# A four-layer convolution network: gathers under every later image, one LSTM chain per image instead of pairs

## The chip, the cores and the metric

The kernel runs on one core of one Trainium2 chip. The time is the device time of one launch in microseconds. One launch computes the whole network for a batch of four images of 32 channels and 96 by 96 pixels.

## The reference

Four layers are applied in turn, each added to its input, and each after a normalisation of every channel of every image (32 groups of one channel).

```python
x = x + attention(_gn(x))   # windows of 8x8 queries, 14x14 keys (halo 3), 4 heads of 8
x = x + lstm(_gn(x))        # along the image's last axis, 96 steps, hidden 128, then linear to 32
x = x + deformable(_gn(x))  # 3x3: offsets and masks by a convolution, 4 corners gathered
                            # at computed places, weighted, then a 3x3 convolution
x = x + block(_gn(x))       # each 8x8 block b becomes M b M^T
```

The LSTM of one image runs over 96 rows as 96 independent sequences:

```python
def step(carry, xg):
    h, c = carry
    g = xg + h @ W_hh.T
    i, f, gg, o = jnp.split(g, 4, axis=-1)
    c = jax.nn.sigmoid(f) * c + jax.nn.sigmoid(i) * jnp.tanh(gg)
    h = jax.nn.sigmoid(o) * jnp.tanh(c)
    return ((h, c), h)
```

The deformable layer needs, for every pixel and each of nine taps, four neighbouring pixels at a place known only when the offsets are.

## The kernel before

All four images lie in SBUF (`x`), each as 4 strips of 24 rows by 32 channels on 128 partitions. Five engines each run a list of instructions written out by hand, and meet at semaphores. The lists have the same stages.

**Stages of an image.** `attention(p)` goes through 24 unit groups (`NU`), each with score products (line 1391), a maximum on DVE (956), turned scores (1405), an exponential on ScalarE (658) and sums (1422). Its keys and queries are split into bfloat16 parts, stored to HBM and loaded back in stacks by SP's queue (lines 421 to 446). `lstm(pair)` runs two images at once, 96 steps. `prepare(p)` turns the image into a table in HBM (`sample_table`, 1602, 762, 1185), computes offsets in three chunks (`NCH`, 1613), and on DVE the gather indices and weights (`pixel_math`, index at 1241). `transform(p)` is the last layer.

**Gathers.** An image's gathers are 72 units; a unit is 128 pixels with nine taps. GpSimd issues nine indirect DMAs a unit (line 575) into one of six slots of `got` (`RING`), as soon as the chunk's index is there (571) and DVE has consumed the unit six before (572). DVE's `unit` (869) multiplies by the weights (875), adds twice (877, 880) and transposes (884); every three units PE convolves (`convolve`, 1305, line 1312: nine taps, 18 passes), and every two such groups DVE adds the rows to the image (`add_rows`, 886) and records statistics for the last layer.

**When DVE takes a unit.** DVE and PE have points in their lists (`point`, 894 and 1315): 78 in an attention, 96 in an LSTM (one a step), 10 in a preparation, 4 in a transform. `DUE`, computed by `due_units` (122), says how many units must be done at each point; the counts are spread evenly over a stage. DVE waits at the point for what has not been gathered. The order of stages is: attention 0, attention 1, LSTM of images 0 and 1, preparation 0, attention 2 (47 units), preparation 1 (8), attention 3 (46), LSTM of images 2 and 3 (29), preparation 2 (8), 13 points, transforms 0 and 1, preparation 3, transform 2, 58 more units under 66 points, transform 3.

**The two LSTMs.** Images 0 and 1 run as two interleaved chains (lines 1490 to 1502): each step of each chain has four products of `whh` with the last hidden state (`hist`), a tanh of g, one sigmoid over i, f and o (742), on DVE `prod`, `gc` (1151, 1155), a tanh (745) and `hist` (1157). A chain has two PSUM banks, g and i in one. Images 2 and 3 run as one joint chain with products 192 wide (lines 1518 to 1531), a PSUM bank for each gate. The input part of the gates is computed for two steps at once by 12 bfloat16 products.

## Time and profile before

| | us |
|---|---|
| median of 3 runs | 5191.02 |
| lowest, highest | 5170.79, 5208.35 |
| profiled execution | 5204.93 |
| span of the profile | 5202.8 |
| mean granted TensorE clock | 0.65 |

The busy shares of the span in 40 equal slices of 130 us, in tenths, and the granted clock of TensorE in tenths:

```profile
PE   5878788555554455445446666224102100200102
PEld 4656688343333333333234444123001100200101
DVE  4757555444433453444344444414321421321322
ACT  3545444222111112211122222001000000000000
POOL 1000000455555546565634445657677577577574
PEclk9968899756666655655568887556555555555555
```

PE is TensorE's products, PEld its weight loads (one beside each product), POOL is GpSimd, SP is SyncE, whose queue issues loads and stores. A line of an answer by stretches gives, for each engine, its busy time and the number of its instructions in that stretch. "Remote" as a releaser is something that the profile doesn't show. Stages are cut at the ScalarE square root of each stage's normalisation (line 598), the first four at 28.95, 294.11, 561.46 and 924.37 us.

### The profile page before, as it was taken

Reading aid. Unit: us, or ns where it says so; the run is one execution under the profiler, and the core shown is the slowest. Engines: PE = TensorE matmul, PEld = TensorE weight load, DVE = VectorE, ACT = ScalarE, POOL = GpSimd, SP = SyncE. Lnnn points to the kernel's source line nnn. Section 1 sums busy time; section 2 is a strip of 40 time slices with the busy share of each in tenths; the row PEclk is TensorE's granted clock in tenths of the full one; section 3 lists DMA queues with packets and bytes.
Section 4 is the critical chain, followed back from the end, with each engine's and each line's share of the span. In section 5 each row is a group of like instructions: output and inputs, shape, how many; then the busy total and the mean of one; then the engine's idle time right before and its main releaser. Section 6 shows DMA issues by size and latency. Waiting matters only on the chain.

```text
span 5202.8 us, 48495 instructions
## 1 busy us (share of the span) xinstructions
PE 2299.8 (44%) x17800; PEld 1740.4 (33%) x17800; DVE 2085.3 (40%) x3941; ACT 954.3 (18%) x2070; POOL 2588.0 (50%) x2614
## 2 busy tenths in 40 slices
PE   5878788555554455445446666224102100200102
PEld 4656688343333333333234444123001100200101
DVE  4757555444433453444344444414321421321322
ACT  3545444222111112211122222001000000000000
POOL 1000000455555546565634445657677577577574
PEclk9968899756666655655568887556555555555555
DMA  5535200243322233333121112113111111111121
GB/s 187 154 120 154 68 6 1 83 140 93 91 83 57 87 102 94 85 91 90 47 70 52 33 32 89 43 57 98 45 52 49 37 51 49 46 51 50 36 53 41
DMA packets 192240, 373.08 MB, mean 72 GB/s; under 512 B 58990, under 2 KB 88942, under 8 KB 191998
## 3 DMA queue, kind: packets, MB, share of 16 engines
q0 software_dynamic: 82944, 170.04, 12.5%
q1 hardware_dynamic: 106676, 197.94, 12.4%
q8 instruction: 142, 2.33, 0.2%
q10 hardware_dynamic: 2384, 2.00, 0.1%
q14 instruction: 94, 0.77, 0.1%
HBM read 264.55 MB, written 104.33 MB: 71 GB/s over the span
## 4 chain that ended last, share of the span: by engine, by line
another core or an unknown queue 34%; PE 20%; DVE 14%; issue 14%; POOL 9%; ACT 3%; DMA 1%; SPq 0%; DVEq 0%; POOLq 0%; ACTq 0%
POOL got L575 9%; DVE got L875 2%; PE gates L1502 2%; PE gates L1531 2%; PE bank L1312 2%; DVE mx L956 2%; PE bank L1422 2%; PE bank L1361 1%; PE bank L1613 1%; PE gates L1391 1%; DVE red L877 1%; PE gates L1405 1%; DVE samp L880 1%; ACT sig L731 1%
## 5 line engine op out<-in xcount | busy, mean ns | idle before, releaser
L575 POOL DMA_INDIRECT got<-sample_table,index x2592 | 2574.6, 993 | 2539.7 <-DVE index L1241 920.3
L1312 PE MATMUL bank<-turned,wout 128*128 128x96 f32 x1728 | 358.7, 386 | 1354.5 <-issue 724.2
L1312 PEld LDWEIGHTS bank<-turned,wout 128*128 128x128 f32 x1728 | 337.5, 295 | 1382.3 <-issue 852.5
L875 DVE TENSOR_TENSOR got<-got,weight 128x1152 f32<-128x1152 f32 x288 | 388.2, 1348 | 524.9 <-DMA got<-sample_table,index 524.5
L956 DVE TENSOR_REDUCE mx<-gates 128x2 f32<-128x392 f32 x576 | 298.7, 556 | 629.7 <-remote 357.9
L1422 PE MATMUL bank<-pt,v 98*18 98x128 f32 x4608 | 276.0, 339 | 210.9 <-issue 197.4
L884 DVE STREAM_TRANSPOSE turned<-samp 128x288 f32<-128x288 f32 x288 | 137.7, 478 | 523.7 <-remote 432.3
L658 ACT ACTIVATE pt<-gates 98x512 f32<-98x512 f32 x384 | 219.1, 594 | 566.0 <-remote 290.3
L1391 PE MATMUL gates<-kst,qst 96*128 96x196 bf16 x1152 | 204.1, 302 | 117.2 <-DVE mx L956 63.2
L598 ACT ACTIVATE std<-bank,eps 128x1 f32<-128x1 f32 x16 | 4.2, 261 | 1315.5 <-PE bank L1302 805.5
L1531 PE MATMUL gates<-hist,whh 128*128 128x192 f32 x760 | 185.2, 399 | 132.9 <-DVE hist L1148 116.8
L1422 PEld LDWEIGHTS bank<-pt,v 98*18 98x18 f32 x4608 | 132.9, 113 | 297.2 <-issue 264.9
L1502 PE MATMUL gates<-hist,whh 128*128 128x96 f32 x1520 | 208.1, 283 | 36.7 <-DVE hist L1157 36.7
L877 DVE TENSOR_TENSOR red<-got 128x576 f32<-128x576 f32 x288 | 218.2, 758 | 9.9
L1405 PE MATMUL gates<-qst,kst 98*98 98x128 bf16 x1536 | 181.9, 259 | 82.0 <-issue 57.6
L1531 PEld LDWEIGHTS gates<-hist,whh 128*128 128x128 f32 x760 | 158.8, 236 | 157.1 <-DVE hist L1148 134.3
L1613 PE MATMUL bank<-near,cw 128*128 128x384 f32 x432 | 172.2, 540 | 85.5 <-issue 84.8
L1502 PEld LDWEIGHTS gates<-hist,whh 128*128 128x128 f32 x1520 | 187.4, 194 | 52.4 <-DVE hist L1157 47.0
L1405 PEld LDWEIGHTS gates<-qst,kst 98*98 98x98 bf16 x1536 | 150.4, 157 | 97.1 <-issue 66.9
L1361 PE MATMUL bank<-osb,hrows 128*32 128x192 f32 x1536 | 131.9, 423 | 106.3 <-issue 68.9
L1391 PEld LDWEIGHTS gates<-kst,qst 96*128 96x128 bf16 x1152 | 101.6, 113 | 217.8 <-issue 108.4
L658 ACT ACTIVATE pt<-bank 98x512 f32<-98x512 f32 x192 | 114.2, 595 | 264.7 <-remote 188.5
(150 smaller groups left out, 3581.6 us busy)
## 6 DMA issues: line engine op xcount, KB each, us to landing
kst<-k_parts SPq DMA_DIRECT2D x96, 441.0 KB
got<-sample_table,index POOLq DMA_INDIRECT x2592
qst<-q_parts SPq DMA_DIRECT2D x96, 288.0 KB
k_parts<-kp SPq DMA_DIRECT2D x24, 882.0 KB
k_parts<-kp SPq DMA_DIRECT2D x24, 588.0 KB
q_parts<-qp SPq DMA_DIRECT2D x24, 576.0 KB
sample_table<-tab SPq DMA_DIRECT2D x8, 1568.0 KB
q_parts<-qp SPq DMA_DIRECT2D x24, 384.0 KB
```

What stands on the lines that cost most here:

```text
L575: pool.indirect_dma_start(out=got[:, uu % RING, n, :], out_offset=None, in_=tables[p], in_offset=bass.IndirectOffsetOnAxis(ap=at, axis=0)) ...
L658: act.activation(pt[:, n % PSLOTS].rearrange("p a c n -> p (a c n)"), st_ps[n % SLOTS][0:HKEYS, :], ACT.Exp).then_inc(exp_done, 1)
L875: dve.tensor_tensor(corners, corners, w, ALU.mult).then_inc(weighted, 1)
L877: dve.tensor_tensor(red[:, :, :], got[:, slot, :, 0:2 * C], got[:, slot, :, 2 * C:4 * C], ALU.add).then_inc(reduced, 1)
L956: dve.tensor_reduce(mx[:, U % 2, j // 3, 2 * (j % 3):2 * (j % 3) + 2], s_ps[j % 2][:, 0:2 * KEYS].rearrange("p (k n) -> p k n", n=KEYS), A ...
L1312: mm = pe.matmul(out_ps[n % 2][:, at:at + GN], wout[:, tap, :], turned[:, k % 2, tap, :], start=(tap == 0), stop=(tap == NTAP - 1))
L1391: mm = pe.matmul(s_ps[j % 2][:, KEYS * k:KEYS * (k + 1)], qst[0:ROWS, U % KR, j // 3, blk].rearrange("p s q -> p (s q)"), kst[0:ROWS, U % ...
L1405: mm = pe.matmul(st_ps[n % SLOTS][0:HKEYS, at:at + P], kst[0:ROWS + 2, U % KR, pair, blk, HKEYS * chunk:HKEYS * (chunk + 1)], qst[0:ROWS + ...
L1422: mm = pe.matmul(pv_ps[at:at + 2 * (D + 1), 2 * QS * s:2 * QS * (s + 1)], v[:, G % 2, 2 * (2 * s + k) + chunk, j, 2 * pair:2 * pair + 2, : ...
L1502: mm = pe.matmul(gate(a, n)[:, h:h + W], whh[:, w], hist[:, a, (t - 1) % HIST, :], start=False, stop=True, skip_group_check=True)
L1531: mm = pe.matmul(gates_all[:, at:at + 2 * W], whh[:, HID * g:HID * (g + 1)], hist[:, :, (t - 1) % HIST, :], start=False, stop=True, skip_g ...
L1613: mm = pe.matmul(off_ps[half][:, 0:CH // 2 * BLK], cw[:, tap, :], near[:, top:top + MROWS // 2, tap % 3:tap % 3 + W], start=(tap == 0), st ...
```

## The change

Every image now has its own LSTM, a single chain of 96 steps, and the stages come image by image. Attention, LSTM and preparation of image p hold the points at which the gathers of image p-1 are consumed: 28, 31 and 7 units for p = 1, then 29, 32 and 11, and 29, 32 and 11. All four transforms come at the end with the last 78 units. In the LSTM, each gate has its own PSUM bank, i and f get a sigmoid and a semaphore of their own, and o another; the input products wait for o's sigmoid. The queue of SP and the lists of the other engines follow the same order. `x_parts`, `xs`, `xn`, `part`, `sig` and the others lose the dimension over two images, so the store of a chunk of `part` must be done before the next chunk is computed. The statistics of the last layer get a tile for all four images. The memsets of the attention's edges, the load of the ones rows and the fill of `v` come for each image instead of three times.

```diff
-    stages = ((2 * (6 + 3 * NU) + W + PREP_POINTS, 0),
-              (6 + 3 * NU, 47), (PREP_POINTS, 55),
-              (6 + 3 * NU, 101), (W, 130), (PREP_POINTS, 138),
-              (REST[0], 138 + REST[0]), (NT + 1, 153), (NT + 1, 156), (TABLE_POINTS, 160), (2, 162), (REST[1], 162 + REST[1]), (2, 171),
-              (REST[2], 171 + REST[2]), (2, 196), (REST[3], 196 + REST[3]), (NT + 1, 230), (REST[4] - FLUSH, B * UNITS), (FLUSH, B * UNITS))
+    stages = [(6 + 3 * NU + W + PREP_POINTS, 0)]
+    for p in range(1, B):
+        stages += [(6 + 3 * NU, ATTENDED[p]), (W, STEPPED[p]), (PREP_POINTS, PREPARED[p])]
+    stages += [(NT + 1, SHARED[0]), (NT + 1, SHARED[1]), (REST[0], SHARED[1] + REST[0]), (NT + 1, SHARED[2]),
+               (REST[1] - FLUSH, B * UNITS), (FLUSH, B * UNITS)]
...
-REST = (13, 7, 23, 30, 58 + FLUSH)
...
+ATTENDED = (0, 28, 95, 167)
+STEPPED = (0, 59, 127, 199)
+PREPARED = (0, 66, 138, 210)
+SHARED = (213, 216, 230)
+REST = (10, 58 + FLUSH)
...
+        gate = [bank[1 + n][:, 0:2 * W] for n in range(4)]
+        lin_ps = bank[5][:, 0:LIN * R]
...
(scalar engine, a step)
+                    act.wait_ge(g_done, tt + 1)
+                    wait(act, prods_done, tt)
+                    act.activation(gc[:, 0, :], gate[0][:, h:h + W], ACT.Tanh)
+                    act.wait_ge(if_done, tt + 1)
+                    act.activation(sig[:, 0:2, :], gates_all[:, 512:1536].rearrange("p (g m) -> p g m", g=2)[:, :, h:h + W],
+                                   ACT.Sigmoid).then_inc(if_act, 1)
+                    act.wait_ge(o_done, tt + 1)
+                    wait(act, hid_done, tt)
+                    act.activation(sig[:, 2, :], gate[3][:, h:h + W], ACT.Sigmoid).then_inc(o_act, 1)
+                    act.wait_ge(cell_done, tt + 1)
+                    act.activation(tcell[:, :], gc[:, 1, :], ACT.Tanh).then_inc(tanh_done, 1)
...
(vector engine)
+                    if k >= 1:
+                        dve.wait_ge(parts_out, 16 * n)
...
+                    dve.wait_ge(o_act, tt + 1)
+                    dve.wait_ge(tanh_done, tt + 1)
+                    dve.tensor_tensor(hist[:, t % HIST, :], sig[:, 2, :], tcell[:, :], ALU.mult).then_inc(hid_done, 1)
...
(tensor engine)
+                    wait(pe, o_act, W * p + first)
+                    xin = xs[:, :, first:first + 2, :].rearrange("p j t f -> p t j f")
+                    for n, g in enumerate((2, 0, 1, 3)):
+                        w = slice(HID * g, HID * (g + 1))
+                        pe.matmul(gate[n], wa[:, w], xin, start=True, stop=False, skip_group_check=True)
+                        pe.matmul(gate[n], wb[:, w], xin, start=False, stop=False, skip_group_check=True)
+                        mm = pe.matmul(gate[n], bw[0:96, w], ones[0:96, :], start=False, stop=(first == 0), skip_group_check=True)
...
+                    for n, g in enumerate((2, 0, 1, 3)):
+                        mm = pe.matmul(gate[n][:, h:h + W], whh[:, HID * g:HID * (g + 1)], hist[:, (t - 1) % HIST, :], start=False, stop=True,
+                                       skip_group_check=True)
+                        if n != 1:
+                            mm.then_inc((g_done, None, if_done, o_done)[n], 1)
...
(all engines)
-            attention(0)
-            attention(1)
-            lstm(0)
-            prepare(0)
-            attention(2)
-            prepare(1)
-            attention(3)
-            lstm(1)
-            prepare(2)
-            points(REST[0])
+            for p in range(B):
+                attention(p)
+                lstm(p)
+                prepare(p)
             transform(0)
             transform(1)
-            prepare(3)
-            points(REST[3])
+            points(REST[0])
             transform(2)
-            points(REST[4])
+            points(REST[1])
             transform(3)
```

## Rows read from the trace of the kernel before

**Rows 1.** The page: busy time of each engine, share of the span, instructions

```profile
PE 2299.8 (44%) x17800; PEld 1740.4 (33%) x17800; DVE 2085.3 (40%) x3941; ACT 954.3 (18%) x2070; POOL 2588.0 (50%) x2614
```

**Rows 2.** Stages: window, us, busy us (count) per engine, PE clock, DMA, GB/s

```profile
29.00:294.00 265.00, 207.84 (x2716) 156.95 (x2716) 167.92 (x320) 133.85 (x250) 8.22 (x11) 0.92 0.46 137
294.00:561.00 267.00, 213.97 (x2716) 160.78 (x2716) 163.15 (x314) 133.36 (x249) 0.00 (x0) 0.76 0.46 137
561.00:924.00 363.00, 308.64 (x2874) 285.28 (x2874) 200.78 (x651) 172.63 (x597) 0.00 (x0) 0.96 0.09 25
924.00:989.00 65.00, 45.35 (x167) 29.26 (x167) 41.94 (x94) 18.04 (x31) 23.74 (x24) 0.84 0.37 120
989.00:1775.00 786.00, 386.55 (x2988) 259.13 (x2988) 308.14 (x516) 137.23 (x250) 451.76 (x454) 0.59 0.30 85
1775.00:1890.00 115.00, 65.91 (x222) 43.15 (x221) 66.26 (x128) 18.39 (x32) 63.74 (x62) 0.69 0.29 88
1890.00:2626.00 736.00, 353.31 (x2985) 254.00 (x2985) 305.26 (x514) 137.26 (x250) 422.45 (x424) 0.58 0.32 88
2626.00:3180.00 554.00, 345.14 (x1622) 246.90 (x1622) 242.83 (x490) 142.76 (x310) 247.28 (x256) 0.81 0.17 47
...
4066.00:5174.00 1108.00, 134.15 (x613) 126.62 (x614) 286.61 (x408) 5.73 (x10) 778.77 (x783) 0.51 0.18 48
```

**Rows 3.** Gathers grouped by line: busy us, mean ns, idle before and its releasers

```profile
L575 POOL DMA_INDIRECT got<-sample_table,index x2592 | 2574.6, 993 | 2539.7 <-DVE index L1241 920.3 <-DVE red L877 851.4 <-issue 768.0
```

**Rows 4.** DVE's line 875, one a unit, in the last stage

```profile
4066.00:5174.00 1108.00, 122.73 (x92) 0.51 0.18 48
```

**Rows 5.** Six-us slices through a burst of gathers in the fourth attention

```profile
2047.00:2053.00 6.00, 4.46 (x39) 2.65 (x39) 5.86 (x12) 3.23 (x9) 4.85 (x4) 0.50 0.38 87
2053.00:2059.00 6.00, 6.00 (x55) 5.18 (x57) 5.90 (x10) 2.14 (x4) 4.72 (x4) 0.50 0.56 187
...
2065.00:2071.00 6.00, 2.97 (x11) 2.05 (x11) 0.00 (x0) 0.00 (x0) 4.48 (x6) 0.60 0.21 53
...
2077.00:2083.00 6.00, 1.48 (x4) 1.37 (x5) 0.00 (x0) 0.00 (x0) 4.30 (x5) 0.50 0.21 51
2085.00:2091.00 6.00, 5.26 (x65) 3.41 (x65) 4.14 (x8) 2.38 (x5) 0.00 (x0) 0.58 0.02 4
```

**Rows 6.** Timeline of the joint LSTM: start, us, instruction, idle before

```profile
2997.64 1.49 PE L1531 MATMUL gates<-hist,whh 128*128 128x192 f32 x8
...
3003.45 0.33 ACT L728 ACTIVATE gc<-gates 128x192 f32<-128x192 f32 x1 [6.54 <-remote]
```

**Rows 7.** Timeline of the pair LSTM, one chain from products to products

```profile
703.60 0.25 PE L1490 MATMUL gates<-xs,wa 128*128 128x192 bf16 x1
...
704.61 2.08 PE L1502 MATMUL gates<-hist,whh 128*128 128x96 f32 x16
...
705.70 0.41 ACT L742 ACTIVATE sig<-gates 128x288 f32<-128x288 f32 x1 [0.20 <-PE gates L1502]
706.14 0.36 DVE L1151 TENSOR_TENSOR prod<-sig,gc 128x192 f32<-128x192 f32 x1 [0.64 <-ACT sig L742]
...
706.83 0.28 ACT L745 ACTIVATE tcell<-gc 128x96 f32<-128x96 f32 x1 [0.72 <-DVE gc L1155]
...
707.14 0.26 DVE L1157 TENSOR_TENSOR hist<-sig,tcell 128x96 f32<-128x96 f32 x1 [0.35 <-ACT tcell L745]
...
707.46 0.46 PE L1502 MATMUL gates<-hist,whh 128*128 128x96 f32 x2 [0.77 <-DVE hist L1157]
```

**Rows 8.** Timeline of the tail: a wait of DVE, and a convolution

```profile
4916.40 0.48 DVE L884 STREAM_TRANSPOSE turned<-samp 128x288 f32<-128x288 f32 x1 [39.22 <-remote]
...
4917.27 4.13 PE L1312 MATMUL bank<-turned,wout 128*128 128x96 f32 x18 [84.63 <-DVE x L890]
```

**Rows 9.** ScalarE: first and last tanh of the joint LSTM

```profile
2643.84 0.33 ACT L728 ACTIVATE gc<-gates 128x192 f32<-128x192 f32 x1 [1.03 <-PE gates L1520]
...
3171.97 0.36 ACT L735 ACTIVATE tcell<-gc 128x192 f32<-128x192 f32 x1 [1.02 <-DVE gc L1146]
```

More of the change, by code:

```diff
@@ L1171, in lstm @@
+                        if t == at + 4:
+                            last_part(k)
                     point()
-                if JOINT[pair]:
-                    add_linear_joint(W // LIN - 1)
-                for a in range(0 if JOINT[pair] else 2):
-                    add_linear(W // LIN - 1, a)
+                add_linear(W // LIN - 1)
             def prepare(p):
@@ L1205, in prepare @@
                     point()
-                    if p == B - 1 and m < NCH - 1:
-                        points(REST[1 + m])
             def pixel_math(p, m):
@@ L1538, in linear_joint, with linear @@
-                def linear_joint(g):
-                    for a in range(2):
-                        wait(pe, lin_added[a], W // LIN * pair + g)
+                        if n != 1:
+                            mm.then_inc((g_done, None, if_done, o_done)[n], 1)
+                def linear(g):
+                    wait(pe, lin_added, W // LIN * p + g)
                     at = LIN * g % HIST
                     for j in range(J):
-                        mm = pe.matmul(lin_joint[C * j:C * (j + 1), :], wlin[:, :], hist[:, :, at:at + LIN, R * j:R * (j + 1)],
-                                       start=True, stop=True)
-                    mm.then_inc(lin_done[0], 1)
@@ L1547, in linear @@
[L1547 to L1557 removed]
+                        mm = pe.matmul(lin_ps[C * j:C * (j + 1), :], wlin[:, :], hist[:, at:at + LIN, R * j:R * (j + 1)], start=True, stop=True)
@@ L1575, in lstm @@
[L1575 to L1586 removed]
+                pe.wait_ge(bias_ones, p + 1)
@@ L1587, in lstm @@
+                pe.wait_ge(steps_in, 32 * (p + 1))
+                inputs(0)
+                for t in range(W):
+                    if t > 0:
+                        recurrence(t)
+                    if t % 2 == 1 and t + 1 < W:
+                        inputs(t + 1)
+                    if t % LIN == 0 and t > 0:
+                        linear(t // LIN - 1)
                     point()
-                for a in range(2):
-                    pe.wait_ge(hid_done[a], W * (pair + 1))
-                    linear(a, W // LIN - 1)
+                pe.wait_ge(hid_done, W * (p + 1))
```

425 lines of the change are left out of this document (126 added, 299 removed).

## The prediction

> **What bounds the kernel now.** I first read the busy shares [rows 1]: no engine is above half busy, so the time is a sequence of stages, each with its own limit. GpSimd is empty for the first eighteen hundredths of the span and then never free again for long: its work is 2592 indirect gathers, nine for each of the 288 units. Cut by stage [rows 2], two attentions (265 and 267 us) and the pair LSTM (363) run before the first gather is issued in the window 924 to 989. At the other end stand 1108 us, 4066 to 5174, with 778.77 us of GpSimd against 286.61 of DVE and 134.15 of PE.
>
> The gather group's own row [rows 3] gives the floor: 2574.6 us busy and 768.0 us of short pauses between issues are 3342.6 us for 288 units, **11.6 us a unit**. The rest of GpSimd's idle time behind its start is 851.4 us, waiting for a buffer of the ring of six to come free (it waits for DVE's `red`). So span = first gather (about 958: the 24 issues before 989 are 31 us) + 3343 + 851 + about 50. A change helps if it starts the gathers earlier, or shrinks that 851.
>
> Where do the 851 lie? The third attention takes 786 us and issues 454/9 = 50.4 units, the fourth 736 us and 424/9 = 47.1 [rows 2]. Attention alone takes 266. So a unit under attention costs (786-266)/50.4 = 10.3 and (736-266)/47.1 = 10.0 us: almost what it costs alone. The slices of one burst of gathers show why [rows 5]: PE takes 57 weight loads in 6 us, later 11, then 5, while DVE and ACT do nothing, and 65 as soon as GpSimd stops. Under a long burst attention stands still. Under the joint LSTM it differs: 554 us for 96 steps with 29 units, PE 1622 weight loads instead of 2985. There a burst is one unit long, and only now and then everything waits for its end [rows 6]: PE's eight products at 2997.64 are followed by ScalarE's tanh only at 3003.45, 4.3 us after their last.
>
> **The change, part by part.** The profiled span is 5202.8 us; its run took 5204.93, 14 above the median 5191.02. I sum the span by stages and carry the difference over.
>
> *First attention*: unchanged, 29 + 265 = 294.
>
> *One chain for one image.* A step of a chain in the pair LSTM, from [rows 7]: products at 704.61 to sigmoid 705.70 is 1.09 us; then 0.44 to `prod`, 0.69 over `gc` to tanh, 0.31 to `hist`, 0.32 to the next products: 2.85. A pass is 2.08/16 = 0.13 us. The edit lets the sigmoid of i and f start after six passes instead of eight (-0.26) and cuts it from 288 to 192 columns (-0.08 by 0.41 against the 0.33 of a tanh over 192 [rows 6]): 2.51. The output gate's sigmoid fits beside `prod`. The input products wait for it now; twelve at 0.083 us (they fill PE from 703.60 to the 704.61 of the next products) take 1.0 us from 1.45 on and end as the next products may start. The second chain hid nothing else, so cover is gone: what PE loses is now on the chain. At half clock passes take 0.23 (4.13/18, a convolution of the tail, granted clock 0.51 [rows 2, 8]); the step becomes about 3.1, with inputs 4.3. Granted clock was 0.96 in the pair LSTM, PE 308.64 of 363 us busy, and 0.81 in the joint one, 345.14 of 554 [rows 2]. The single chain leaves PE idle like the latter, so 38% of the time at 1.2 GHz: 1/(0.62/2.51+0.38/3.7) = 2.9 us, 278 for 96 steps. Ends: all at 2.4 GHz 241, all at 1.2 GHz 355. Around the steps lie 22 us: 554 less the 528 between the joint LSTM's first and last tanh [rows 9] is 26, and one of its two combines is saved, about 4. Together 300 without gathers.
> The row says that clock follows what PE did before. The Trainium skill (TensorE: Matmul & The Clock Gate, Part 1) says that the throttled state is the default and activity releases it; if that kept a half-idle PE at half clock throughout, the steps would take the 355 end, and the sum would be about 105 us longer (77, and 0.3 a unit for 95 units).
>
> *First preparation* stays 65: 294+300+65 = 659. First gather at about 628 instead of 958: **330 us earlier**.
>
> *Three attentions with 28, 29 and 29 units* instead of two with 47 and 46. POOL also fills the ring in the first, 31.3 issued. The price of a unit is at most the 10.1 above. Its lower bound is from the first slices of the burst: in 12 us of gathers PE takes 39+57 = 96 weight loads where free attention takes 2716/265 = 10.2 per us, 123; that is 2.6 us lost, some 2 of restart (the fast slice begins 2 us behind the slow one) and half of the unit's 3.1 us of DVE work (286.61/92 in the tail, [rows 2, 4]), about 6 in all. With 28 units in 78 points, 2988/28 = 107 loads lie between units, about as many as one burst lets through, so bursts stay one or two units long; also, between the two attentions 3.3 more units cost 50 us, 15 each, so the price rises with density. I take **8**: 266+31.3*8 = 516, and 266+29*8 = 498 twice. SP's extra ones-rows load and two fills an image are hidden by the statistics at the start, as in attention 2.
>
> *Three LSTMs with 31, 32 and 32 units.* A PE budget of 1622 loads is 52 a unit. GpSimd needs 11.6 us a unit: floor. Behind it the chain: 278/31 = 9 plus 2.6 (3.1 us of DVE work and a third of a 2 to 4 us convolution, of which the chain's ACT and PE parts hide half to a third) is 11.6 too. So slots come free as fast as gathers fill them and bursts merge, two or three units long. Three units are 34.8 us, in which PE gets some 130 loads by [rows 5], of 156; the other 26 at 5 per us are 5, and 2 of restart: 14 a unit. Two units with the hole that the joint LSTM has [rows 6], taken after some 50 loads (14 a step): 23.2 us, then 50 at 5 per us and 2: 17 to 18. Between 11.6 and 17 I take **13.8**: 22+31*13.8 = 450, 22+32*13.8 = 464 twice. whh and wlin are loaded four times instead of twice, under the casts, which takes nothing; columns(1) now waits for the store before it, some 3 us within the 22.
>
> *Preparations* with 7, 11 and 11 units: 115 with 8 now [rows 2]; 11 are 11*11.6 = 128. So 105, 130, 130. The separate statistics tile costs nothing: nothing waits for it.
>
> *Tail.* The last 92 units take 1108 us, 12.04 each [rows 2, 4]; it contains holes of 39 us in which DVE waits for a convolution [rows 8]. Now 78 are left instead of 150: 78*12.04 = 939, and the last transform's 29. Transforms 0 to 2 lie beside them. Output stores of all images go last in SP's queue; those of 0 to 2 land under gathers.
>
> Sum: 659+516+450+105+498+464+130+498+464+130+939+29 = **4882**, 321 under the span. 5191-321 = **4870 us**.
>
> **Rivals.** (a) *Gathers hide fully in the LSTM.* For it: joint LSTM bursts rarely stall. Against: it is slower, 2.9 loads per us instead of 5. Then 11.6 (+22): 382, 393, 393, 210 less: 4660. The Trainium skill (Runtime: NRT & Kernel Launch, Instruction fetch mechanics) has instruction supply run by itself and mostly hidden, which would give PE no reason to slow; by it this rival, and the trace's slices speak against it. (b) *Attention's price stays 10.1*, as two attentions show: +66+61+61, 5058. (c) *Slower: the fast single chain behaves like attention.* PE's products crawl while GpSimd issues, so nothing overlaps: 300+31*10.1 = 613, then 623 twice, and attention at 10.1: 4870+481+188 = 5539. It decides from a unit price in the LSTM of 13.8+321/95 = 17.2 on (15.2 with (b)). For it: [rows 5], and bursts merge. Against: [rows 6] stalls only 4 us. (d) *The order changes nothing*: would need the 330 us of the earlier start given back in idle GpSimd, price 17 in the LSTM and 8 in attention: 5174.
>
> **Numbers.** Forecast 45%, (a) 15%, (b) 22%, (c) 10%, (d) 8%. 80% range: from just above (a), 4700, to above (b) and (d), 5220. A measurement of this kernel tells about 1% from no change. Below 5139 lie the forecast, (a) and most of (b): 0.77. Within 1% (part of (b), (d)): 0.10. Above 5243: (c) and the edge of (d), 0.13.
>
> **What would show it.** First gather near 630; attention 2 to 4 at 500 to 520; LSTM windows at 450 to 465 with bursts of two or three units and a granted clock near 0.8; GpSimd's wait for `red` near 860 in spite of the earlier start; 940 for the last 78 units. Wrong, if the first LSTM is above 340 (clock), if a loaded LSTM is above 550, or if attention is above 560.

## The result, and the profile after

The kernel after takes **5298.9 us** (median of 10 runs, 5262.6 to 5316.4), the kernel before 5195.6 us in the same comparison: ratio 1.019, 95% interval 1.016 to 1.022. It is slower, by 1.9%; I had forecast 4870 us, 6% faster, and a range that ended at 5220. The profiled run spans 5293.3 us.

Here are its stages in order, cut at the same square root (now line 586): attention 1 and LSTM 1, preparation 1, then attention, LSTM and preparation of images 2, 3 and 4, and the tail. Columns as in [rows 2].

```profile
29.00:289.00 260.00, 207.49 (x2716) 156.77 (x2716) 165.12 (x315) 134.36 (x252) 8.32 (x11) 0.92 0.48 141
289.00:631.00 342.00, 250.65 (x1436) 219.92 (x1436) 101.34 (x326) 112.55 (x396) 0.00 (x0) 0.64 0.05 14
631.00:696.00 65.00, 45.40 (x166) 29.16 (x166) 42.26 (x97) 18.29 (x33) 23.91 (x24) 0.84 0.36 116
696.00:1264.00 568.00, 321.45 (x2878) 226.96 (x2878) 249.26 (x432) 137.51 (x250) 273.80 (x282) 0.63 0.35 97
1264.00:1783.00 519.00, 300.78 (x1616) 267.30 (x1616) 194.49 (x463) 110.70 (x397) 266.57 (x273) 0.59 0.17 44
1783.00:1889.00 106.00, 57.51 (x202) 38.70 (x202) 62.87 (x123) 18.17 (x31) 60.27 (x60) 0.73 0.30 92
1889.00:2443.00 554.00, 318.71 (x2896) 227.67 (x2896) 253.30 (x440) 137.42 (x250) 261.56 (x271) 0.62 0.35 98
2443.00:2967.00 524.00, 302.87 (x1634) 269.48 (x1634) 196.51 (x465) 111.62 (x397) 274.64 (x283) 0.59 0.17 45
2967.00:3109.00 142.00, 66.76 (x220) 41.80 (x220) 75.48 (x144) 18.17 (x31) 90.44 (x89) 0.64 0.28 84
3109.00:3662.00 553.00, 337.26 (x2896) 239.27 (x2896) 254.09 (x440) 136.59 (x250) 271.26 (x278) 0.60 0.35 100
3662.00:4177.00 515.00, 308.42 (x1634) 274.69 (x1634) 196.92 (x466) 111.62 (x396) 274.88 (x283) 0.58 0.17 45
4177.00:4308.00 131.00, 64.70 (x220) 41.95 (x220) 72.63 (x133) 18.57 (x31) 88.52 (x86) 0.67 0.30 89
4308.00:5275.00 967.00, 150.04 (x660) 138.73 (x660) 255.49 (x377) 17.25 (x31) 660.59 (x668) 0.51 0.18 49
```

Against [rows 2]: the four LSTMs take 342 + 519 + 524 + 515 = 1900 us, the pair and the joint one took 363 + 554 = 917: **983 more**. The four attentions take 260 + 568 + 554 + 553 = 1935 instead of 265 + 267 + 786 + 736 = 2054: 119 less. Everything else (preparations, tail, the 29 at the start) takes 1458 instead of 2232: 774 less. Together +90, the difference of the spans (5293.3 against 5202.8). So the earlier start and the shorter tail came as meant, and the LSTMs ate them.

The gathers' group says the same from GpSimd's side (compare [rows 3]):

```profile
L563 POOL DMA_INDIRECT got<-sample_table,index x2592 | 2546.4, 982 | 2657.3 <-DVE red L846 1258.1 <-issue 772.4 <-DVE index L1170 626.8
```

GpSimd starts 293 us earlier (`index` 626.8 instead of 920.3), and its wait for `red` grows from 851.4 to 1258.1, by 407. What it gained at the front it gives back waiting for a free buffer while the serial stages are late.

Where are they late? In an LSTM, the timeline shows it best. This is one step of the second LSTM at the end of a run of two units (columns: start, us, engine, line, instruction, idle before it and its releaser):

```profile
1484.99 0.33 ACT L714 ACTIVATE sig<-gates 128x192 f32<-128x192 f32 x1 [1.18 <-remote]
1485.35 0.36 DVE L1087 TENSOR_TENSOR prod<-sig,gc 128x192 f32<-128x192 f32 x1 [2.96 <-ACT sig L714]
1485.75 0.26 DVE L1091 TENSOR_TENSOR gc<-prod 128x96 f32<-128x96 f32 x1
...
1487.10 0.25 ACT L718 ACTIVATE sig<-gates 128x96 f32<-128x96 f32 x1 [1.78 <-remote]
...
1487.63 0.26 DVE L1094 TENSOR_TENSOR hist<-sig,tcell 128x96 f32<-128x96 f32 x1 [1.62 <-ACT sig L718]
...
1489.30 1.91 PE L1416 MATMUL gates<-hist,whh 128*128 128x96 f32 x8
...
1492.15 0.94 POOL L563 DMA_INDIRECT got<-sample_table,index  x1 [0.30 <-issue]
1495.58 0.25 ACT L712 ACTIVATE gc<-gates 128x96 f32<-128x96 f32 x1 [8.06 <-remote]
```

TensorE's eight passes (four products of two passes each) end at 1491.2. ScalarE's tanh, which waits for the second of them, begins at 1495.58, 2.5 us after the last gather ends (1492.15 + 0.94); until then everything stands. The step before had its late handoffs from TensorE to ScalarE too (1.78 us idle before the sigmoid at 1487.10). The handoffs from ScalarE to VectorE and within VectorE are prompt (sigmoid ends at 1485.32, `prod` starts at 1485.35 and ends at 1485.71, `gc` starts at 1485.75). Call a run a row of gathers with less than 0.6 us between them. Taken over the three loaded LSTMs, the sigmoid of i and f starts 0.04 us (median) behind the end of its product if that end lies in the first 8 us of a run, 2.8 us if it lies between 8 and 12, and 4.4 us later in a run; `hist` behind its tanh stays at 0.10 throughout. Slices of 4 us through another run of gathers, 1373.3 to 1396.2, show how it builds up:

```profile
1374.00:1378.00 4.00, 2.02 (x8) 1.78 (x8) 1.08 (x5) 1.40 (x5) 3.08 (x4) 0.50 0.19 49
1378.00:1382.00 4.00, 3.49 (x18) 3.18 (x19) 1.50 (x5) 1.12 (x4) 2.89 (x4) 0.50 0.18 49
1382.00:1386.00 4.00, 2.34 (x12) 2.08 (x10) 2.46 (x4) 0.25 (x1) 3.29 (x3) 0.50 0.19 49
1386.00:1390.00 4.00, 1.67 (x8) 1.67 (x8) 0.88 (x3) 1.00 (x4) 2.94 (x4) 0.50 0.19 49
1390.00:1394.00 4.00, 0.36 (x2) 0.11 (x1) 0.61 (x2) 0.33 (x1) 2.93 (x4) 0.50 0.19 49
1394.00:1398.00 4.00, 3.06 (x18) 2.95 (x19) 0.26 (x1) 0.42 (x2) 1.85 (x2) 0.50 0.21 52
```

PE's products are 26 in the first 8 us, 20 in the next 8, 2 in the slice after them, and 18 as the run ends.

"Remote" in these rows means that no instruction ends shortly before the signal. The trace does record when each semaphore is raised, and this tells which of the two engines is late. TensorE's signal for the tanh of 1495.58 is recorded at 1495.56, 5.6 us behind the end of its pass (a modelled end, 1489.94); those for the two sigmoids come at 1495.62 and 1495.66. Wherever the sigmoid of i and f was late in the three loaded LSTMs, it started 0.02 us (median) behind TensorE's signal. Of 757 recorded signals of these products 34% come more than 0.5 us behind the product's end, the latest 10.1 us, while all 1717 of ScalarE's in the whole run come 0.01 us behind their instruction. In the first LSTM no signal of TensorE is late. So ScalarE isn't held up: what comes late is the completion of TensorE's products.

The first LSTM, which has no gathers, has its own surprise. A step in the middle of it:

```profile
500.21 0.26 DVE L1094 TENSOR_TENSOR hist<-sig,tcell 128x96 f32<-128x96 f32 x1 [0.42 <-ACT tcell L720]
...
500.53 1.78 PEld L1416 LDWEIGHTS gates<-hist,whh 128*128 128x128 f32 x8 [1.60 <-DVE hist L1094]
500.53 2.02 PE L1416 MATMUL gates<-hist,whh 128*128 128x96 f32 x8 [1.36 <-DVE hist L1094]
...
501.31 0.25 ACT L712 ACTIVATE gc<-gates 128x96 f32<-128x96 f32 x1 [1.20 <-PE gates L1416]
502.16 0.33 ACT L714 ACTIVATE sig<-gates 128x192 f32<-128x192 f32 x1 [0.60 <-PE gates L1416]
502.52 0.36 DVE L1087 TENSOR_TENSOR prod<-sig,gc 128x192 f32<-128x192 f32 x1 [1.72 <-ACT sig L714]
...
503.60 0.26 DVE L1094 TENSOR_TENSOR hist<-sig,tcell 128x96 f32<-128x96 f32 x1 [0.42 <-ACT tcell L720]
```

From `hist` to `hist` this step takes 3.39 us, and the eight passes take 2.02 us to their end: TensorE is at 1.2 GHz. The 95 steps take 3.42 us on average, not my 2.9. They are of three kinds: 28 take 2.69 us, at full clock; the others are at half clock for all or some of their passes and take about 3.38 or, where input products stand in the way, mostly 4.15. The granted clock of this stage is 0.64 (the row from 289 in the first fence), not the 0.81 that I took over from the joint LSTM.

### The profile page after: what moved, and what is told of

The parts are those of the page before. It is cut to its first block and busy times, and to the rows that moved or that the text cites. A ratio compares the mean times of both kernels' runs of the same rounds, so it can differ in the third digit from the quotient of the medians.

```text
span 5293.3 us, 53002 instructions
## 1 busy us (share of the span) xinstructions
PE 2743.1 (52%) x19232; PEld 2182.4 (41%) x19232; DVE 2127.7 (40%) x4233; ACT 1089.5 (21%) x2749; POOL 2559.8 (48%) x2614
## 3 DMA queue, kind: packets, MB, share of 16 engines
q8 instruction: 153, 2.51, 0.2%
## 5 line engine op out<-in xcount | busy, mean ns | idle before, releaser
L563 POOL DMA_INDIRECT got<-sample_table,index x2592 | 2546.4, 982 | 2657.3 <-DVE red L846 1258.1
L1416 PE MATMUL gates<-hist,whh 128*128 128x96 f32 x3040 | 672.3, 394 | 440.7 <-DVE hist L1094 368.4
L1416 PEld LDWEIGHTS gates<-hist,whh 128*128 128x128 f32 x3040 | 612.5, 299 | 504.9 <-DVE hist L1094 422.5
L1234 PE MATMUL bank<-turned,wout 128*128 128x96 f32 x1728 | 341.2, 380 | 686.5 <-issue 241.2
L1087 DVE TENSOR_TENSOR prod<-sig,gc 128x192 f32<-128x192 f32 x384 | 135.3, 352 | 958.8 <-ACT sig L714 684.5
L1406 PE MATMUL gates<-xs,wa 128*128 128x192 bf16 x768 | 266.8, 347 | 269.6 <-ACT sig L718 161.5
L1408 PE MATMUL gates<-ones,bw 96*128 96x192 bf16 x768 | 272.6, 355 | 0.0
L1407 PE MATMUL gates<-xs,wb 128*128 128x192 bf16 x768 | 271.8, 354 | 0.0
L712 ACT ACTIVATE gc<-gates 128x96 f32<-128x96 f32 x384 | 96.4, 251 | 840.2 <-PE gates L1416 443.1
L1406 PEld LDWEIGHTS gates<-xs,wa 128*128 128x128 bf16 x768 | 103.5, 135 | 314.1 <-ACT sig L718 178.5
```

The lines of the kernel that those rows point to most:

```text
L563: pool.indirect_dma_start(out=got[:, uu % RING, n, :], out_offset=None, in_=tables[p], in_offset=bass.IndirectOffsetOnAxis(ap=at, axis=0)) ...
L1234: mm = pe.matmul(out_ps[n % 2][:, at:at + GN], wout[:, tap, :], turned[:, k % 2, tap, :], start=(tap == 0), stop=(tap == NTAP - 1))
L1406: pe.matmul(gate[n], wa[:, w], xin, start=True, stop=False, skip_group_check=True)
L1407: pe.matmul(gate[n], wb[:, w], xin, start=False, stop=False, skip_group_check=True)
L1408: mm = pe.matmul(gate[n], bw[0:96, w], ones[0:96, :], start=False, stop=(first == 0), skip_group_check=True)
L1416: mm = pe.matmul(gate[n][:, h:h + W], whh[:, HID * g:HID * (g + 1)], hist[:, (t - 1) % HIST, :], start=False, stop=True, skip_group_check= ...
```

## The experiments

Each ratio is against the kernel before, run beside it. The groups e1 to e4, e5 to e8, e9 to e12, e13 to e16, and e17 with e18 ran on different chips, and the kernel before took 5245, 5232, 5192, 5234 and 5179 us beside them; its third attention, 786 us above, takes 798 in e2 and 799 in e7, where nothing in it was changed. So differences of 1 to 2% between groups are not read. Stages are read as above; "issued" is the number of gathers in the stage divided by nine.

**e1, no gathers.** In GpSimd's loop

```diff
+            then(pool.memset(got[:, :, :, :].rearrange("p r n c -> p (r n c)"), 0.0))
...
-                    for n in range(NTAP):
-                        ...
-                        pool.indirect_dma_start(...).then_inc(gathered[uu % RING], 16)
+                    pool.sem_inc(gathered[uu % RING], 16 * NTAP)
```

> The kernel after, with the 2592 gathers left out: GpSimd only reports them as landed, VectorE, TensorE and ScalarE do all the rest on a constant. It shows what the stages cost without GpSimd, with VectorE's work on the units still in them. Theory A (the gathers' bursts are what makes attention and LSTM long): attention 2 to 4 take 260 us and the 3.1 us of VectorE work a unit only partly beside them, 260 to 310 each instead of 554 to 568; the LSTMs fall from 515 to 524 to about 342 plus 31 times 0.5 to 2.6, 360 to 420. Theory B (VectorE's work in the chain and TensorE's clock make the LSTM long, the gathers little): the LSTMs stay at 450 or more. Total by A about 2400 to 2700 us.

3448 us. Attention 3, and the last LSTM:

```profile
1497.00:1825.00 328.00, 246.70 (x2897) 192.74 (x2897) 250.24 (x441) 135.46 (x251) 0.00 (x0) 0.74 0.37 112
2641.00:3039.00 398.00, 282.27 (x1634) 249.48 (x1634) 195.26 (x463) 111.92 (x395) 0.00 (x0) 0.66 0.05 12
```

Theory A, by the stages. An LSTM with 31 units of VectorE's work and no gathers takes 392 to 399 us, so VectorE's share is (398-342)/31 = 1.8 us a unit, and the gathers' share of the 515 to 524 is another 4. Attention: 325, 328 and 333, 2.1 to 2.4 for VectorE and 7.1 to 7.8 for the gathers; that is 15 to 23 us above the 310 at which my range ended. The total is 750 us above the 2700 at which its range ended: I had summed it wrong, since the lower ends of my own stages with the 695 us before them already make 2555, without preparations and tail.

**e2, the joint chain alone.** In the kernel before, `JOINT = (True, True)`.

> The kernel before, with its joint chain (one chain that computes two images in wider instructions) in the first LSTM too, where no gather runs. It gives the joint chain's own time, and so what 29 units cost in the second one (554 us). Theory A (a unit costs 5 to 6 us in an LSTM of either kind): 554 less 29 times 5.5, about 395. Theory B (the joint chain hides its units, 1 to 2 us each): 500 to 525.

1.023 (1.019 to 1.028). The joint LSTM without gathers takes

```profile
554.00:1035.00 481.00, 315.68 (x1436) 218.30 (x1436) 154.05 (x356) 142.92 (x308) 0.00 (x0) 0.82 0.07 19
```

481 us, so the 29 units cost the joint LSTM (554-481)/29 = 2.5 us each, between the theories' numbers, nearer B: if VectorE's share is 1.8 here too, almost nothing is left for the gathers. And **two images cost 481 us jointly or 363 as a pair, but 2*342 = 684 one by one**: four images are 1368 against 844, 524 us more of serial work before any gather. Of the 983 us that the LSTMs grew by, the other 459 are units: 1900-1368 = 532 now, 554-481 = 73 before.

**e3, an uneven spread.** `ATTENDED`, `STEPPED`, `PREPARED` to (0, 24, 67, 162), (0, 44, 112, 192), (0, 52, 122, 202).

> The kernel after with its units spread unevenly: attentions 2, 3, 4 with 24, 15 and 40 units (28, 29, 29 before the edit), LSTMs 2, 3, 4 with 20, 45 and 30 (31, 32, 32). If a unit has one price in each stage (9.8 us in attention, 5.6 in the LSTM): attentions of 260 + 9.8 a unit, about 530 (27 issued), 410, 650; LSTMs of 454, 590, 510. If the price rises with density, because bursts merge (the reason I gave for 8 us): attention 3 under 380 and attention 4 over 700; the LSTM with 45 units over 650, the one with 20 under 420.

1.043 (1.038 to 1.048). LSTM 2, attention 3, LSTM 3, attention 4:

```profile
1228.00:1671.00 443.00, 292.10 (x1563) 258.36 (x1563) 161.01 (x414) 110.86 (x397) 165.78 (x174) 0.60 0.14 37
1789.00:2212.00 423.00, 272.90 (x2806) 201.84 (x2806) 211.45 (x379) 135.18 (x250) 140.10 (x146) 0.69 0.37 110
2212.00:2908.00 696.00, 315.11 (x1706) 278.57 (x1706) 237.30 (x520) 110.02 (x396) 403.24 (x405) 0.58 0.17 45
3056.00:3730.00 674.00, 349.48 (x2950) 243.31 (x2950) 287.63 (x487) 137.51 (x249) 361.98 (x364) 0.60 0.32 90
```

Attention: 16.2 and 40.4 issued cost 10.1 and 10.2 each over 260 (attention 2, 27.3 in 531 us: 9.9). **The price is the same at low and at high density**; my 8 was wrong at each load tried. LSTM: 19.3 and 45.0 issued cost 5.2 and 7.9 over 342 (LSTM 4, 29.3 in 529: 6.4), rising as the bursts, all 20 of one unit in LSTM 2, merge in LSTM 3 into 15 runs of two to five units, most of them three.

**e4, TensorE kept busy.** In every second step of the chain

```diff
                     if t % 2 == 1 and t + 1 < W:
                         inputs(t + 1)
+                    elif t + 1 < W:
+                        for _ in range(4):
+                            pe.matmul(misc_ps[:, 0:512], wa[:, 0:HID], wa[:, 0:512], start=True, stop=True)
```

> The kernel after with four products of 512 bfloat16 columns into an unused bank in every second LSTM step, while the chain waits for ScalarE and VectorE; their result is not used. In the first LSTM after, the granted clock is 0.64 and a step takes 3.38 us, a pass 0.214. Theory A (TensorE loses its clock in the single chain because it idles, and this is what the first LSTM's 342 us are over my 300): the clock there rises above 0.85 and the first LSTM takes 270 to 290 us; each loaded LSTM gains 30 to 60; in all 100 to 250 us less. Theory B (the idle share doesn't set the clock here, or the products stand in the way): the first LSTM stays at 335 or more.

1.016 (1.012 to 1.021), so no gain on the whole over after's 1.019, where I had expected 100 to 250 us. The first LSTM:

```profile
295.00:569.00 274.00, 213.23 (x1606) 156.25 (x1630) 101.39 (x326) 105.69 (x396) 0.00 (x0) 0.97 0.07 18
```

342 became 274 and the granted clock 0.64 became 0.97: theory A holds there. But the loaded LSTMs, each of which I had expected 30 to 60 us shorter, grew from 519, 524 and 515 to 537, 549 and 538 although their clock rose too (0.59 to 0.72). Under long bursts the clock doesn't set the time.

**e5, breaks between gathers.** The spread of e3, and behind the fifth and ninth gather of a unit

```diff
+                        if n in (4, 8) and uu < PREPARED[-1]:
+                            for _ in range(5):
+                                idles += 1
+                                pool.memset(idle[:, :], 0.0).then_inc(idle_step, 1)
+                                pool.wait_ge(idle_step, idles)
```

> The uneven spread of e3 (attentions 27, 16 and 40 units issued, LSTMs 19, 45, 29), and GpSimd fills a small unused tile for about 2.8 us after the fifth and after the ninth gather of each of the first 202 units, so that no run of gathers is longer than about 6.5 us; a unit takes GpSimd about 17 us. Theory A (TensorE and ScalarE get only a limited number of instructions through while gathers are issued without a break, and a short break restores them): the LSTM with 19 units falls from 443 to 375 to 395 us, the attention with 16 from 423 to 300 to 340, the attention with 27 from 531 to about 460; the stages with 45 and 40 units are bound by GpSimd, about 770 and 690. Theory B (each gather costs its own share wherever it stands): all stages stay within 15 us of e3 or grow, the LSTM with 19 units at 440 to 460, the attention with 16 at 420 or more.

1.039 (1.035 to 1.044). Attention 2, LSTM 2, attention 3:

```profile
711.00:1132.00 421.00, 270.63 (x2842) 203.53 (x2842) 236.87 (x416) 135.21 (x250) 333.84 (x444) 0.69 0.42 120
1132.00:1511.00 379.00, 269.88 (x1563) 237.74 (x1563) 161.43 (x414) 111.94 (x397) 299.07 (x394) 0.65 0.17 45
1631.00:1992.00 361.00, 260.37 (x2806) 195.36 (x2806) 211.52 (x380) 135.39 (x250) 285.21 (x375) 0.73 0.46 134
```

The LSTM falls from 443 to **379 us with 20.9 units issued: 342 + 20.9*1.8 = 380**, which is VectorE's share and nothing for the gathers. Attention falls from 531 and 423 to 421 and 361, where GpSimd itself needs 23.1 and 19.6 times 17, 393 and 333. Where many units stand, GpSimd is the bound (LSTM 3: 718, with 40.3 issued). Theory A for the LSTM; for attention it holds by direction, with 361 us where I had expected 300 to 340. The whole gains nothing clear (1.039 for e3's 1.043).

**e6, a quarter of the bytes.** Rows of 128 bytes, as many as before, from other places of the table: what is computed from them is not the samples, and `got` is cleared once as in e1.

```diff
-                            out=got[:, uu % RING, n, :], out_offset=None, in_=tables[p],
+                            out=got[:, uu % RING, n, 0:C], out_offset=None, in_=tables[p].rearrange("t (k c) -> (t k) c", c=C),
```

> The kernel after with rows of 128 bytes in the gathers instead of 512, from other places of the table: the number of gathers, rows and issues is the same, the bytes are a quarter; what is computed from them is not the samples. Theory A (issuing is what stands in the way of the other engines): attentions 2 to 4 stay at 545 to 570 us, LSTMs at 505 to 525, the tail at 12 us a unit, total within 1% of after. Theory B (the bytes in flight slow the others): attentions fall below 480, LSTMs below 460.

1.026 (1.021 to 1.031), 0.7% over after. Attention 583, 548, 561, LSTMs 529, 549, 542: nothing shorter by more than 6 us. It isn't the bytes. (The number of rows and of issues is the same, so it says nothing of these.)

**e7, more units under the joint LSTM.** In the kernel before:

```diff
-              (6 + 3 * NU, 101), (W, 130), (PREP_POINTS, 138),
+              (6 + 3 * NU, 101), (W, 143), (NCH + 2, 144), (PREP_POINTS - NCH - 2, 149),
```

> The kernel before with 42 instead of 29 units under its joint LSTM, 14 fewer in pure gather stages behind; nothing else moved. A unit costs the joint LSTM 2.4 us (550 us with 28.4 units, 481 with none) and the tail 12. Theory A (the joint chain sends few products a microsecond and so hides its units as long as bursts stay single): the joint LSTM takes 481 + 42 * 2.5 to 4, 585 to 650 us, and the whole 60 to 130 us less than before, 1 to 2.5%. Theory B (POOL's bursts merge there too, and each unit more costs its 11.6 us): 700 us or more for the LSTM, no gain.

1.007 (1.005 to 1.010). The joint LSTM takes 702 us with 37.0 issued, against 550 with 28.4: 17 to 18 us for each one more. Its bursts had all been one unit long (29 of them, 34 products in each by the median, what the chain asks for: 1436/481*11.2 = 33); now 10 of 21 are two, three or four long. Theory B. That cheap 2.5 us a unit holds only while bursts stay single.

**e8, one sigmoid.** i, f and o in one activation behind all passes.

> The kernel after with one part undone: one sigmoid over i, f and o behind all eight passes, instead of one for i and f behind six and one for o. My step price had 0.34 us for it at full clock; at the half clock that the first LSTM shows (a pass 0.214) it is 0.43 + 0.08 = 0.5 a step. Theory A (the chain's length is on the path): the first LSTM grows from 342 by 35 to 50 us; the loaded LSTMs by less, 0 to 30, since there the end of a burst sets the time. Theory B (input products or the clock set the step): no change in the first LSTM.

1.034 (1.029 to 1.038). The first LSTM takes 378 instead of 342 (0.38 us a step), the loaded ones 531, 534 and 548 instead of 519, 524 and 515. Theory A, at the lower end of its range; the split is worth about the 0.34 us that I gave it.

**e9 to e12, fewer units, with and without breaks.** 15, 17, 17 units under attention and 22 under each LSTM, the rest in stages of gathers alone. `PAUSE` clearings behind gathers 5 and 9, for units issued under attention or LSTM: none, 5, 2, and 5 with the idle products of e4.

```diff
+                        if n in BREAKS and any(a <= uu - RING < b for a, b in PACED):
+                            for _ in range(PAUSE):
+                                ...
```

> The kernel after with fewer units under the serial stages, no breaks in the gathers: 15, 17 and 17 under attentions 2 to 4 (28, 29, 29 after), 22 under each LSTM (31, 32, 32); the rest stands in stages of gathers alone (4, 22 and 22 units between LSTM and preparation, the others in the tail). Control of the next two. By e3's prices: the LSTMs 342 + 22 * 5.3 = 455 to 460, attentions 260 + 17 * 9.9 = 425 to 430, pure stages 12 a unit. All in all each unit moved out of attention saves 10 and costs 12, out of an LSTM saves 6 to 7 and costs 12: 80 to 250 us longer than after (1 to 5%).

> As e9, and GpSimd clears a small unused tile five times (2.8 us) behind the fifth and the ninth gather of each unit that is issued under an attention or an LSTM: no run of gathers over 6.5 us, some 17 us of GpSimd a unit. Theory A (runs of gathers beyond about 8 us are what stops the others; a short break restores them): LSTMs 342 + 22 * 1.8 = 380 to 390, attentions 297 to 330; 75 and 100 less in each of six stages than e9, about 500 in all, and less than after and before, 4850 to 5000. Theory B (each gather has its share): stages as in e9.

> As e10 with breaks of two clearings (1.1 us) instead of five. Theory A1 (any break restores the others): as e10. A2 (the restored share goes with the length of the break): stages between e9 and e10, LSTMs 400 to 440, attentions 340 to 400.

> As e10, and the four idle products in every second LSTM step of e4. In e4 they cut the first LSTM from 342 to 274 us, and made the loaded ones longer. Theory A (there they came on top of what TensorE could get through under long bursts): with breaks they do no harm, the first LSTM is 274, the others end where GpSimd ends, 22 * 17 = 374 or a little less than in e10. Theory C (they hurt in every LSTM with gathers): the loaded LSTMs 10 us or more longer than in e10.

| | ratio (interval) | attention 2, 3, 4 | LSTM 2 |
|---|---|---|---|
| e9, no breaks | 1.065 (1.060 to 1.070) | 447, 430, 437 | 457 |
| e10, 2.8 us | 1.007 (1.004 to 1.010) | 352, 369, 370 | 400 |
| e11, 1.1 us | 0.998 (0.996 to 1.001) | 369, 380, 394 | 399 |
| e12, 2.8 us, products | 0.991 (0.988 to 0.993) | 338, 360, 375 | 399 |

(LSTM 2 holds the four units behind it too.) The control came out as its prices say. The breaks take 56 or 57 us from the 96 steps of each LSTM and 61 to 95 from each attention, 393 together, where I had expected 500. The whole falls by 302 us only, since fewer units are issued under these stages and the stages of gathers alone, between LSTM and preparation and in the tail, take what was left over. A break of 1.1 us restores the LSTM as fully as one of 2.8 (A1) and attention nearly so, and costs GpSimd less. In e12 the products do no harm where runs are cut: the first LSTM is 66 us shorter, and the 96 steps of the others take 338, 343 and 344 us instead of 368, 360 and 364.

**e13 to e16, the change's own spread with breaks.** e13 is the kernel after with the edit above, `PAUSE = 2`, `BREAKS = (4, 8)`; e14 adds the idle products; e15 has `PAUSE = 1`, `BREAKS = (2, 5, 8)`; e16 is the kernel before with e13's breaks under its attentions 3 and 4.

> The kernel after with its own spread of units, and the two short breaks (1.1 us behind the fifth and the ninth gather) for the units issued under attention and LSTM. GpSimd needs 11.6 + 2.2 = 13.9 us a unit. Theory A (merged and long runs of gathers are the cause of the wrong step, also at the change's own load): LSTMs 31 * 13.9 = 430 to 440 instead of 515 to 524, attentions 260 + 30 * 6.5 = 455 to 470 instead of 553 to 569; 500 less in all, 4780 to 4850, 7% under before. Theory D (breaks help only where few units leave GpSimd room): LSTMs 480 or more, attentions 520 or more, total over 5100.

> As e13 with the four idle products in every second LSTM step. First LSTM 274 instead of 342; loaded ones as in e13 or up to 15 us more, if GpSimd sets them. 50 to 70 us less than e13.

> As e13 with three breaks of one clearing (0.55 us) behind the third, sixth and ninth gather: the same sum of breaks within a fifth, shorter runs, shorter breaks. If the length of a run decides, stages 10 to 40 us shorter than e13; if a break must have a certain length to restore anything, 20 to 90 us longer, towards after.

> The kernel before with the same two short breaks for the units issued under its attentions 3 and 4 (not under the joint LSTM, whose bursts are single). Theory A: attentions of 47 and 50 units are bound by GpSimd, 13.9 a unit, 660 to 700 instead of 786 and 737; total 130 to 200 less than before, about 5020. If so, much of what e13 gains over before isn't the change's but the breaks'.

e13 gives **0.925 (0.922 to 0.928)**, e14 0.914 (0.912 to 0.917), e15 0.907 (0.900 to 0.914), e16 0.973 (0.970 to 0.976). Attention and LSTM of the second image in e13, then the same in e15:

```profile
704.00:1118.00 414.00, 298.22 (x2878) 220.59 (x2878) 250.12 (x434) 135.65 (x250) 317.61 (x363) 0.67 0.45 129
1118.00:1554.00 436.00, 286.63 (x1617) 252.29 (x1617) 194.27 (x460) 112.14 (x397) 334.88 (x382) 0.63 0.19 51
```

```profile
699.00:1141.00 442.00, 312.02 (x2878) 226.94 (x2878) 250.48 (x436) 137.60 (x251) 337.66 (x371) 0.65 0.44 124
1141.00:1535.00 394.00, 277.92 (x1616) 244.80 (x1616) 192.98 (x460) 111.94 (x396) 294.37 (x326) 0.65 0.20 54
```

With runs of three gathers the LSTM with its 31 units of VectorE's work takes 394 us (399 and 403 in the next two): **e1's time without any gather**. Attention still takes 14 to 16 us a unit issued (442 with 30.8, 504 with 33.0, 495 with 31.3), and is longer than in e13 (414, 469, 451): near what GpSimd now needs for one, 13.3 us undisturbed and 14.0 by the median. The wait for `red`, whose growth by 407 us was the loss, is 254.1 instead of 1258.1.

e16 answers the last question: the kernel before had the same loss, but less of it, and breaks give it 2.7%. Between the two kernels with breaks, the change is **faster**: 0.925 against 0.973, about 5% (run side by side; e16 has none under the joint LSTM, which took 575 us there). With e15's three breaks the kernel before wasn't run.

**e17 and e18, the last step.** e15 with the idle products, and the same with clearings of 256 columns instead of 512.

> As e15, with the four idle products in every second LSTM step. They gave 62 us in e14 against e13, all of it in the first LSTM. The same here: 4690 to 4710 against 4762; the loaded LSTMs stay at 395 to 405, where VectorE's work and GpSimd set them.

> As e17 with breaks of half the length (256 columns cleared, about 0.27 us each instead of 0.53). GpSimd then needs some 12.5 us a unit instead of 13.3. If the break's length decides, the stages grow towards those of after; if it is enough that a run of gathers ends, 20 to 60 us less than e17.

e17: 4612 us, **0.891 (0.889 to 0.894), faster than both kernels by 11 and 13%**, by the change, the breaks and the products together; what breaks and products would give the kernel before wasn't measured. e18: 4761 us, 0.920 (0.917 to 0.923). LSTMs 2 and 3 of e17, then of e18:

```profile
1045.00:1441.00 396.00, 276.95 (x1808) 216.78 (x1808) 193.89 (x460) 109.37 (x396) 305.62 (x341) 0.82 0.21 55
2011.00:2415.00 404.00, 282.45 (x1826) 220.08 (x1826) 197.22 (x464) 108.89 (x397) 311.02 (x352) 0.82 0.21 55
```

```profile
1113.00:1528.00 415.00, 290.00 (x1809) 222.62 (x1809) 193.80 (x460) 108.11 (x396) 305.31 (x362) 0.78 0.21 54
2125.00:2578.00 453.00, 295.40 (x1826) 232.13 (x1826) 197.69 (x464) 108.93 (x396) 320.99 (x390) 0.78 0.20 53
```

396 and 404 against 415 and 453; the wait for `red` is 507.9 in e18 and 172.3 in e17. The shorter clearing took 0.33 us by the trace, not 0.27, and left GpSimd without a gather for 0.60 us (median) instead of 0.81. In an LSTM that is too short; the longer one is enough. e17's 4612 us stand 150 under e15's 4762, but these ran on different chips, beside a kernel before of 5179 and 5234 us. By the ratios, 0.891 and 0.907, it is about 1.6%, some 80 us with a margin of some 40, where I had expected 62. The first LSTM gave 69 (343 to 274). The attentions are shorter too (409, 470, 468 instead of 442, 504, 495); in e14, on e13's chip, the products left them at 416, 454 and 456 where e13 has 414, 469 and 451. What made them shorter here stays open, and the two chips differ.

## Why the prediction was wrong, step by step

*First attention and first preparation*: 260 and 65, right. *First gather*: 665 for 628; the difference is the first LSTM.

*One chain for one image*: 342 us for 300. The edit itself was priced right (e8: 0.38 us a step for my 0.34). The error was the clock: I took a share of 38% at 1.2 GHz from the joint LSTM's 0.81, and the chain got 0.64, a share of 72%. With it my own formula gives 1/(0.28/2.51+0.72/3.7) = 3.3 us a step and 336 us. At half clock a step is 3.38 by the trace, with inputs up to 4.15, so the two ends of the formula were about right. TensorE was busy for 250.65 of 342 us, a larger share than in the joint LSTM, but in shorter instructions with a gap in each step. The Trainium skill (TensorE: Matmul & The Clock Gate, HAM oscillation — how this bites in real kernels) says of another kernel that waits longer than the stretches of products between them put the engine back to the half clock. Here the wait is the shorter of the two (1.36 us idle before 2.02 us of passes, 500.53), and the clock fell all the same; e4's rows agree that the gaps are the cause, 0.64 without and 0.97 with work in them. The rule that I had weighed in the prediction (throttled by default) would have given 377 for these 342, nearer than my 300, and I left it at a sentence. Mis-sized by 42 us once without gathers; under long bursts the clock no longer mattered (e4).

*Attentions*: 568, 554, 553 for 516, 498, 498, that is 9.5 to 9.8 us a unit for 8. The step that failed is "28 units in 78 points let bursts stay one or two units long, so the price falls". Bursts were as short as I said, but e3 shows 10 us at 16 units as at 40. A single burst lets attention have 65 to 69 products in 11 us (medians of the stages), where e1's free attention takes 2897/328*11.2 = 99; two units joined get 89 to 106 of some 200. It was rival (b), which I gave 22%, and it costs 163 us against the sum. One reason for a lower price was no measurement: the "2 us of restart" is the distance between two slices that I had cut myself.

*LSTMs*: 519, 524, 515 for 450, 464, 464. My formula 22 + n*p gives p = 16.0, 15.7 and 15.4 for 13.8, another 180 us. The reason that I gave against it was the joint LSTM's [rows 6], a stall of only 4 us. That row was right for its chain and wrong for this one: the joint chain asks for 33 products in a single burst and gets 34 (e2, e7), the single chain asks for 47 and gets 41 to 44, and of 96 in a burst of two it gets about 60. A faster chain meets the limit sooner. That it also frees buffers sooner, and so joins the bursts that it then waits for, fits the counts (7 or 8 runs of two in each of these LSTMs, none in the joint one) but was not tested by itself.

*Preparations and tail*: 106, 142, 131 for 105, 130, 130 and 985 for 968. Nearly right.

Together 42+163+180+14+17-5 = 411, the whole distance from 4882 to 5293. My third rival, "the fast chain behaves like attention", had its point of decision at 15.2 us a unit if (b) held too. The trace has 15.4 to 16.0, (b) holds, and the first LSTM is longer still: slower, as that sentence said. I gave it 10%. Its own prices were too high, though: it had the LSTMs at 613 and 623 and the whole at 5539, and the truth lies between it and the forecast. The fault was to treat (b) and (c) as separate cases with a sum of 32%, though both hang on one mechanism, the gathers' runs, and [rows 5] spoke for both.

What GpSimd does to the others isn't settled to the bottom. Shown: it is the gathers (e1) and not their bytes (e6); in an LSTM it begins some 8 us into a run and grows with the run, and a break of 0.5 us behind every third gather ends it (e15, e17), where one of 0.33 doesn't quite (e18). e13's runs of five and four gathers end it as well, but its unit takes GpSimd 14.9 us, and 31 of these are its LSTM (436, 453, 463). Whether the break itself or the lower pace does it (a unit takes 14.0 us in e15, 13.4 in e18, 11.7 in the kernel after, medians) was not separated. What comes late is the completion of TensorE's products, not ScalarE's start: 34% of the signals of the loaded LSTMs are over 0.5 us late in the kernel after, 4% in e13, 3% in e15, 9% in e17 (none of these over 1.7 us) and 40% in e18.

In attention the breaks don't end it. With e15's runs of three, 49% of TensorE's recorded signals there still come more than 0.5 us late, up to 8.2, and without gathers (e1) none does. So part of attention's remaining price is the same lateness, and how much of it is GpSimd's own pace stays open.

Through which path a run of gathers delays a product, or the signal of its end, stays open. An example from e4: a pass that ends at 1259.97 by the model is signalled at 1267.56, and TensorE starts 29 further passes and products in between. Two paths find no support here. One is the supply of instructions, which the prediction weighed under rival (a): of the packets that the trace marks as instructions none starts between 1476 and 1500, through the stall shown above. The other is VectorE: the Trainium skill (GPSIMD Engine Reference, Key points) says that GpSimd shares its SBUF interfaces with VectorE, with contention in some of VectorE's instructions; that doesn't explain these rows, since VectorE's instructions keep their 0.26 and 0.36 us and start on time.

## What to carry to other kernels

Before work is spread under a long series of indirect gathers, look at how each candidate stage behaves as a *run* of them grows, in the stage's own products a microsecond; a price read under a slower chain doesn't hold for a faster one. Cut the runs: half a microsecond of other work on GpSimd behind every third gather made a unit's gathers 19% longer (14.0 us for 11.7, medians) and the kernel 11% shorter (0.907 against 1.019). Where the profile calls a releaser remote, look up when its semaphore was raised before you say which engine was late. And when two rivals rest on one mechanism, give them their joint chance.

## What the hardware showed that I had not expected

- Gathers of 128-byte rows take GpSimd as long as 512-byte rows (0.99 us each against 0.98; the 61 units of the tail's last long stage: 793 us against 802).
- Four products of 512 bfloat16 columns in every second step, whose result nobody reads, took 68 us off a stage of 342, with the granted clock at 0.97 for 0.64.
- In long runs of gathers on GpSimd the signals of TensorE's products come up to 10 us late, while ScalarE's, and all but two of 3243 of VectorE's, come 0.01 us behind their instructions.
- Two images in one wider chain cost 481 us, in two interleaved chains 363, in two chains one after the other 684.
